# Bias products of the first layer, the adapters and the mix widened from 2 or 4 rows to 128, in a fused 16-step kernel

## The chip, the cores and the metric

The kernel runs on one core of one Trainium2 chip. The metric is the device time of one execution in microseconds (us). Engines are named as in the profile: PE (TensorE matmul), PEld (its weight load), DVE (VectorE), ACT (ScalarE), POOL (GpSimd), SP (SyncE, which issues most DMAs).

## What is computed

The input `x` is 16 matrices of 512 x 512. Four layers follow each other, each added to its input:

```
x = x + L0(x)          # Laplacian along both axes with reflected borders, zX, zY, zR per matrix
x = x + L1(x)          # adapter: z = relu(x @ Wd + bd); y = x + z @ Wu + bu; layernorm(y) * g + b
x = x + L2(x)          # the same form with a second table of adapters
x = x + L3(x)          # h = gelu(x @ W1 + b1); h = ln(h) * g1 + be1          (512 -> 2048)
                       # phi = ln(h @ W2 + b2) * g2 + be2                     (2048 -> 512)
                       # s = (1 - a[l]) * s + a[l] * phi[l], over the 16 matrices l in turn
                       # every fourth l: s = ln(gelu([s, s two steps back] @ Wt + bt)) * gt + bet
```

The adapter of each matrix is picked by an index from a table of 8 (L1) or 10 (L2).

## The kernel before, in words

A matrix is four tiles of 128 rows. Each operand of a product is held as two f16 halves (high part and rest), and a product is three matmuls (high x high, high x rest, rest x high), each with a stationary operand of 128 x 128 and a moving one of 128 x 512. Weights are scaled by `WS` = 256. A bias enters the same PSUM sum as one more matmul: its stationary operand is `ones`, its moving operand holds the high part of the bias in one row and the rest in another, so its contraction runs over 2 rows (`b1r` for the first layer of L3, `btr` for the mix) or 4 rows (`ubs` for an adapter, where two more rows carry the shift of the layernorm).

The program has no loop on the chip. A table `SLOT` gives, for each of the 256 blocks `g` (16 matrices x 4 tiles x 4 blocks of 512 columns of the 2048) and some slots ahead and behind, the events that every engine works off at that place; each engine goes through the same table in the same order. PE does in slot `g`: `up_block(g)` (12 matmuls at line 913 into `hp`, then the bias product at 915), the events of the slot, and `down_block(g - 2)` (12 matmuls at 927 into `phi`). The events on PE are `D` (12 matmuls at 894, the adapter's first product, two per matrix), `U` (the bias product at 959 and three matmuls at 961, the adapter's second product, eight per matrix) and `MX` (the bias product at 973 and 24 matmuls at 978, the mix, four for every fourth matrix). So a matrix takes 16 slots; `U` lies in slots 4 to 7 and 11 to 14 of it, and there its bias product follows that of line 915 directly.

What a block passes through after PE: ACT reads `hp` (Gelu at 555, high part at 547, squares at 561), DVE makes the rest (`hs`, in `hidden`, named `late` in the profile as it lies in that buffer), SP issues a DMA that transposes it to `ht` (`turn_hidden`, 362), and PE reads it two slots later in `down_block`. `up_block(q)` waits for DVE's reading of block q - 2 (`lo_done`). What follows `U`: DVE adds the tile and scales (`adapted`: `y` at line 708, statistics at 710, `y` again), POOL makes the reciprocal deviation (`rstd`, two operations on `tiny`), DVE writes `xr` (`normed`), ACT and DVE split it in `hl` (`turn`), SP issues its transpose (355) for the next product. In slots that have it, POOL and DVE also compute L0 of the next matrix (`lap`). SP issues everything in one order, each with its waits, so a transpose can stand behind loads (`load_vec`, `load_raw`, `load_x`).

Operations of DVE and POOL go through helpers, so most of their rows have the lines 675 (`stt`) and 429 (`tt`); ACT's copies have 547.

At the start POOL sets constants, `ones` among them (lines 519 to 535), before `lap(0, r)`. ACT's copy of the first layer's bias (`b1r`, 659) waits for them and for the bias's load; DVE makes its rest (849). `ubs` is made anew for each adapter by ACT (617, event `UA`) and DVE (768, `UB`), `btr` once (575 and 748, event `B2`).

Of the kernel before, what the change touches and what calls it, by code (L numbers as in the profile page):

```python
# [5 lines left out]
ALU = mybir.AluOpType  # L6
# [3 lines left out]
F16 = mybir.dt.float16  # L10
I32 = mybir.dt.int32

P = 128
L = 16
D = 512
NT = D // P
BK = 128
F = 2048
# [4 lines left out]
WS = 256.0  # L23
# [116 lines left out]
def build(nc, x, zx, zy, zr, id1, id2, alpha, dn_w1, dn_b1, up_w1, up_b1, ln_g1, ln_b1,  # L140
# [6 lines left out]
    with ExitStack() as ctx:  # L147
        def sb(name, shape, dt=F32):
            return ctx.enter_context(nc.sbuf_tensor(name, shape, dt))

        def sem(name):
            return ctx.enter_context(nc.semaphore(name))
# [14 lines left out]
        ws = sb("ws", [P, 2, 2, D], F16)  # L167
        vec = sb("vec", [P, 2, D])
        ubr = sb("ubr", [4, D])
        ubs = sb("ubs", [4, D], F16)  # L170
        y = sb("y", [P, D])
        late = sb("late", [P, 20, D])
        y4 = late[:, 0]
# [9 lines left out]
        crow, g2r, be2r, gtr, betr, abe = (rows[:, n] for n in range(6))  # L183
        la = sb("la", [P, 2, D])
        lh = sb("lh", [P, 2, D])
        b1r = sb("b1r", [2, F], F16)
        btr = sb("btr", [2, D], F16)
        ones = sb("ones", [4, P], F16)
        ident = sb("ident", [2, 2])[:, :]
        cin = sb("cin", [P, 4, L])  # L190
        coef = sb("coef", [P, L, 6])
# [4 lines left out]
        wsm, sgn = tiny[0:4, 3:4], tiny[0:4, 56:57]  # L196
# [11 lines left out]
        s_cin = sem("s_cin")  # L208
        s_small = sem("s_small")
        s_ids = sem("s_ids")  # L210
        s_cst = sem("s_cst")
        s_coef = sem("s_coef")
        s_sig = sem("s_sig")
        s_w1ld = [sem(f"s_w1ld{k}") for k in range(NT)]
# [212 lines left out]
        def _(pool):  # L427
# [75 lines left out]
            def lap(m, r):  # L503
# [9 lines left out]
                if m > 0:  # L513
# [3 lines left out]
                tt(la[:, b], la[:, b], c, ALU.mult, l0q)  # L517

            pool.memset(ident, 0.0).then_inc(s_cst, 1)
            pool.memset(ones[:, :], 1.0).then_inc(s_cst, 1)  # L520
            pool.memset(sgn, WS).then_inc(s_cst, 1)
            pool.memset(nhalf, -0.5).then_inc(s_cst, 1)
            pool.memset(eps, EPS).then_inc(s_cst, 1)
            pool.memset(epsw, WS * WS * EPS).then_inc(s_cst, 1)
            pool.wait_ge(s_cst, 6)
            pool.affine_select(out=ident, in_=ident, compare_op=ALU.not_equal, fill=1.0, base=0,
                               pattern=[[-1, 2]], channel_multiplier=1).then_inc(s_cst, 1)
            pool.affine_select(out=sgn, in_=sgn, compare_op=ALU.is_ge, fill=-WS, base=1,
                               pattern=[[0, 1]], channel_multiplier=-1).then_inc(s_cst, 1)
            pool.wait_ge(s_cst, 8)  # L530
            pool.affine_select(out=wsm, in_=sgn, compare_op=ALU.not_equal, fill=0.0, base=0,
                               pattern=[[0, 1]], channel_multiplier=1).then_inc(s_cst, 1)
            pool.wait_ge(s_cst, 9)
            pool.affine_select(out=wsm, in_=wsm, compare_op=ALU.not_equal, fill=0.0, base=-2,
                               pattern=[[0, 1]], channel_multiplier=1).then_inc(s_cst, 1)
            for r in range(NT):
                lap(0, r)
            for g in sorted(SLOT):
# [6 lines left out]
        def _(act):  # L545
            def copy(out_, in_, done, scale=1.0):
                act.activation(out_, in_, ACT.Copy, scale=scale).then_inc(done, 1)  # L547
# [18 lines left out]
            def event(e):  # L566
                if e[0] == "W2L":
                    load_w2(e[1])
                if e[0] == "W1":
                    k = e[1]  # L570
                    act.wait_ge(s_w1ld[k], 16)
                    copy(w1s[:, 0, k], w1_raw[k], s_w1h, scale=WS)
                if e[0] == "B2":
                    act.wait_ge(s_wtld, 48)
                    copy(btr[:, :], bt_raw, s_btm, scale=wsm[0:2])
                if e[0] == "CE":
                    c = e[1]
                    act.wait_ge(s_csum, 1)
                    copy(w2_raw[c], w2_raw[c], s_gw, scale=bg1[:, c, 1:2])
                if e[0] == "LO":  # L580
                    act.wait_ge(s_cen, e[1] + 1)
                    copy(w2s[:, 0, e[1]], w2_raw[e[1]], s_wsh, scale=WS)
                if e[0] == "WT":
                    h = e[1]
                    act.wait_ge(s_wtld, 16 * (h + 1))
                    act.wait_ge(s_wsl, FC)
                    copy(wts[:, 0, NT * h:NT * h + NT], wt_raw, s_wth, scale=WS)
                if e[0] == "XS":
                    n = e[1]
                    l, j = divmod(n, NT)  # L590
                    act.wait_ge(s_wtl, 2)
                    act.wait_ge(s_bt, 1)
                    wait(act, gst_ld[j % 2], 16 * (nth_mix(n) // 2))
                    copy(xh[:, j % 2], xr[:, l % 2, j], xs_done)
                if e[0] == "CW":
                    w = e[1]
                    act.wait_ge(raw_ld, (w + 1) * 32)
                    wait(act, up_done, w * NT)
                    copy(ws[:, 0], wraw[:, :], wc_hi, scale=WS)
                if e[0] == "D":  # L600
                    _, y_, m = e
                    w, bank = 2 * m + y_, BANK[e]
                    act.wait_ge(dn_done, w + 1)
                    act.wait_ge(vec_ld, (w + 1) * 80)
                    act.activation(fp[:, bank], fp[:, bank], ACT.Relu, bias=dnb, scale=1.0 / WS).then_inc(relu_done, 1)
                    act.wait_ge(relu_done, w + 1)
                    wait(act, up_done, w * NT)
                    copy(zs[:, 0], fp[:, bank], zhi_done)
                if e[0] == "MA":
                    k = nth_mix(e[1])  # L610
                    act.wait_ge(mx_done, k + 1)
                    act.activation(fp[:, 3], fp[:, 3], ACT.Gelu, scale=1.0 / WS).then_inc(mg_done, 1)
                if e[0] == "UA":
                    w = e[1]
                    act.wait_ge(vec_ld, (w + 1) * 80)
                    wait(act, up_done, w * NT)
                    copy(ubs[:, :], ubr[:, :], ubh_done, scale=wsm)
                if e[0] == "AB":
                    l = e[1]
                    act.wait_ge(s_small, 6 * 16)  # L620
                    wait(act, sb_done, l * NT)
                    copy(abe, be2r, ab_done, scale=coef[:, l, 4:5])
                if e[0] == "LP":
                    lap(*e[1:])
# [30 lines left out]
                act.dma_start(w1_raw[k], w1[k * P:(k + 1) * P, :]).then_inc(s_w1ld[k], 16)  # L655
            load_w2(0)
            act.wait_ge(s_b1ld, 16)
            act.wait_ge(s_cst, 10)
            copy(b1r[:, :], b1_raw, s_b1m, scale=wsm[0:2])
            for r in range(NT):  # L660
                lap(0, r)
            act.wait_ge(s_small, 6 * 16)
# [10 lines left out]
        def _(dve):  # L673
            def stt(out_, a, sc, b, op0, op1, done):
                dve.scalar_tensor_tensor(out_, a, sc, b, op0, op1).then_inc(done, 1)  # L675
# [65 lines left out]
            def event(e):  # L741
# [3 lines left out]
                    stt(w1s[:, 1, k], w1_raw[k], WS, w1s[:, 0, k], ALU.mult, ALU.subtract, s_w1l)  # L745
                if e[0] == "B2":
                    dve.wait_ge(s_btm, 1)
                    stt(btr[:, :], bt_raw, WS, btr[:, :], ALU.mult, ALU.subtract, s_bt)
                if e[0] == "CA":
                    dve.wait_ge(s_csum, 1)  # L750
                    dve.tensor_copy(sums, phi[0:2, 0]).then_inc(s_cs, 1)
# [13 lines left out]
                        wts[:, 0, half].rearrange("p k d -> p (k d)"), ALU.mult, ALU.subtract, s_wtl)  # L765
                if e[0] == "UB":
                    dve.wait_ge(ubh_done, e[1] + 1)
                    stt(ubs[:, :], ubr[:, :], sgn, ubs[:, :], ALU.mult, ALU.subtract, ubl_done)
                if e[0] == "CW":
                    w = e[1]  # L770
                    dve.wait_ge(wc_hi, w + 1)
# [74 lines left out]
            dve.tensor_scalar(coef[:, :, 5], coef[:, :, 4], -1.0, 1.0, ALU.mult, ALU.add).then_inc(s_coef, 1)  # L846
            dve.wait_ge(s_coef, 7)
            dve.wait_ge(s_b1m, 1)
            stt(b1r[:, :], b1_raw, WS, b1r[:, :], ALU.mult, ALU.subtract, s_b1)
            dve.wait_ge(xin_ld, 112)  # L850
            for r in range(NT):
                a, c = lh[:, r % 2], xin[:, r + 1]
# [23 lines left out]
        def _(pe):  # L876
# [23 lines left out]
            def up_block(q):  # L900

                n, fc = divmod(q, FB)
                l, j = divmod(n, NT)
                if fc == 0:
                    wait_turn(pe, 2, l, j)
                if q == 0:
                    pe.wait_ge(s_w1l, NT)
                    pe.wait_ge(s_b1, 1)
                wait(pe, lo_done, q - 1)
                cols, h = slice(fc * D, (fc + 1) * D), hp[:, q % 2]  # L910
                for k in range(NT):
                    for u, v in ((0, 0), (0, 1), (1, 0)):
                        pe.matmul(h, x3t[:, u, k, j * P:(j + 1) * P], w1s[:, v, k, cols],  # L913
                                  start=(k == 0 and u == 0 and v == 0), stop=False)
                pe.matmul(h, ones[0:2], b1r[:, cols], start=False, stop=True).then_inc(w1_done, 1)  # L915

            def down_block(q):

# [13 lines left out]
            def event(e):  # L932
# [21 lines left out]
                if e[0] == "U":  # L954
                    _, y_, m, j = e
                    pe.wait_ge(zlo_done, 2 * m + y_ + 1)
                    pe.wait_ge(ubl_done, 2 * m + y_ + 1)
                    bank = take(e)
                    pe.matmul(bank, ones[:, :], ubs[:, :], start=True, stop=False)
                    for u, v in ((0, 0), (0, 1), (1, 0)):  # L960
                        last = pe.matmul(bank, zs[:, u, j * P:(j + 1) * P], ws[:, v, 1], start=False,  # L961
                                         stop=(u == 1))
                    last.then_inc(up_done, 1)
                if e[0] == "MX":
# [5 lines left out]
                        pe.wait_ge(s_wtl, 2)  # L970
                        pe.wait_ge(s_bt, 1)
                    wait(pe, gy_done, nth_mix(n))
                    pe.matmul(fp[:, 3], ones[0:2], btr[:, :], start=True, stop=False)
                    for h in range(2):
                        for k in range(NT):
                            for t, (u, v) in enumerate(((0, 0), (0, 1), (1, 0))):
# [2 lines left out]
                                                 stop=(h == 1 and k == NT - 1 and t == 2))  # L979
                    last.then_inc(mx_done, 1)  # L980

            pe.wait_ge(s_cst, 10)
            for g in sorted(SLOT):
                if 0 <= g < NQ:
                    up_block(g)
# [28 lines left out]
```

## Time and profile before

| | |
|---|---|
| median of 3 runs | 1914.39 us (1913.98 to 1917.01) |
| the profiled execution | 1913.92 us, of which the span from first to last instruction is 1912.2 us |
| mean granted PE clock | 0.977 of full speed |
| busy share of the span | PE 92%, PEld 38%, DVE 71%, ACT 42%, POOL 45% |
| matmuls | 7732, each with its weight load |
| bias products | 256 at line 915, 128 at line 959, 16 at line 973 |

Busy PE counts overlapping matmuls, so it says when PE had work in it, not at what pace; the pace is read from the starts of successive matmuls. The chain of waits is followed back from the last instruction to what released it; idle time of an engine is given with what ended it, and "issue" there means that the profile shows nothing that the engine waited for.

### The profile page before, as it was taken

Reading aid. Unit: us, or ns where it says so; the run is one execution under the profiler, and the core shown is the slowest. Engines: PE = TensorE matmul, PEld = TensorE weight load, DVE = VectorE, ACT = ScalarE, POOL = GpSimd, SP = SyncE. Lnnn points to the kernel's source line nnn. Section 1 sums busy time; section 2 is a strip of 40 time slices with the busy share of each in tenths; the row PEclk is TensorE's granted clock in tenths of the full one; section 3 lists DMA queues with packets and bytes.
Section 4 is the critical chain, followed back from the end, with each engine's and each line's share of the span. In section 5 each row is a group of like instructions: output and inputs, shape, how many; then the busy total and the mean of one; then the engine's idle time right before and its main releaser. Section 6 shows DMA issues by size and latency. Waiting matters only on the chain.

```text
span 1912.2 us, 25246 instructions
## 1 busy us (share of the span) xinstructions
PE 1764.7 (92%) x7732; PEld 724.5 (38%) x7732; DVE 1358.0 (71%) x2026; ACT 796.6 (42%) x1787; POOL 852.1 (45%) x1078
## 2 busy tenths in 40 slices
PE   0638979999999999999999999999999999999996
PEld 0113324434444444444444443434444444444442
DVE  6566776878676787868677786868678686867433
ACT  2144434444444444444444434444444444444331
POOL 3183444545444454535445453545445454543112
PEclk9868989999999999999999999999999999999998
DMA  8415555466646356565645445565645456554321
GB/s 241 116 24 143 110 126 116 101 134 114 140 95 138 83 106 133 106 149 111 140 92 127 99 95 133 110 145 113 141 87 124 95 100 143 111 115 90 77 54 47
DMA packets 568051, 216.21 MB, mean 113 GB/s; under 512 B 520424, under 2 KB 536808, under 8 KB 565226
## 3 DMA queue, kind: packets, MB, share of 16 engines
q1 hardware_dynamic: 565228, 206.21, 50.6%
q10 hardware_dynamic: 2688, 8.39, 1.2%
q8 instruction: 62, 1.02, 0.2%
q14 instruction: 73, 0.60, 0.1%
HBM read 71.91 MB, written 16.78 MB: 46 GB/s over the span
## 4 chain that ended last, share of the span: by engine, by line
PE 59%; DVE 13%; POOL 8%; issue 7%; DMA 6%; SPq 5%; ACT 1%; DVEq 0%; POOLq 0%; ACTq 0%
PE phi L927 22%; PE hp L913 22%; PE fp L978 4%; DMA late<-late 4%; PE fp L894 4%; PE fp L961 4%; POOL tiny L429 3%; PE hp L915 3%; DVE late L675 3%; DVE hl L675 2%; DVE tiny L710 2%; DVE y L675 2%; POOL lh L429 1%; POOL x L429 1%; POOL la L429 1%
## 5 line engine op out<-in xcount | busy, mean ns | idle before, releaser
L913 PE MATMUL hp<-w1s,x3t 128*128 128x512 f16 x3072 | 713.2, 383 | 45.0 <-DVE late L675 37.7
L927 PE MATMUL phi<-w2s,late 128*128 128x512 f16 x3072 | 710.5, 382 | 22.5 <-DMA late<-late 22.3
L429 POOL TENSOR_TENSOR tiny<-tiny 128x1 f32<-128x1 f32 x544 | 271.4, 499 | 907.0 <-DVE tiny L679 646.4
L913 PEld LDWEIGHTS hp<-w1s,x3t 128*128 128x128 f16 x3072 | 301.2, 98 | 416.6 <-DVE late L675 40.6
L927 PEld LDWEIGHTS phi<-w2s,late 128*128 128x128 f16 x3072 | 292.3, 98 | 390.9 <-DMA late<-late 32.1
L555 ACT ACTIVATE hp<-hp 128x512 f32<-128x512 f32 x256 | 148.8, 581 | 490.7 <-PE hp L915 487.4
L675 DVE SCALAR_TENSOR_TENSOR late<-hp,late 128x512 f16<-128x512 f32 x256 | 174.4, 681 | 78.2 <-ACT late L561 78.2
L675 DVE SCALAR_TENSOR_TENSOR xr<-y,tiny,xr 128x512 f32<-128x512 f32 x128 | 173.5, 1356 | 74.2 <-POOL tiny L429 74.2
L547 ACT ACTIVATE hl<-xr 128x512 f16<-128x512 f32 x128 | 80.5, 629 | 337.4 <-DVE xr L675 337.4
L547 ACT ACTIVATE late<-hp 128x512 f16<-128x512 f32 x256 | 152.8, 597 | 43.2 <-DMA late<-late 35.7
L561 ACT ACTIVATE late<-hp 128x512 f16<-128x512 f32 x256 | 151.6, 592 | 0.0
L675 DVE SCALAR_TENSOR_TENSOR y<-fp,xr 128x512 f32<-128x512 f32 x128 | 87.7, 685 | 83.6 <-PE fp L961 83.1
L894 PE MATMUL fp<-ft,ws 128*128 128x512 f16 x384 | 93.5, 396 | 56.0 <-DMA ft<-hl 56.0
L675 DVE SCALAR_TENSOR_TENSOR hl<-xr,hl 128x512 f16<-128x512 f32 x128 | 106.2, 829 | 17.6 <-ACT hl L547 10.5
L675 DVE SCALAR_TENSOR_TENSOR la<-x,coef,la 128x512 f32<-128x512 f32 x64 | 64.6, 1009 | 74.3 <-POOL la L429 74.1
L429 POOL TENSOR_TENSOR lh<-xin 128x510 f32<-128x510 f32 x120 | 114.4, 972 | 2.1 <-DVE x L675 2.1
L961 PE MATMUL fp<-ws,zs 128*128 128x512 f16 x384 | 107.0, 388 | 0.0
L429 POOL TENSOR_TENSOR xr<-x,vec 128x512 f32<-128x512 f32 x64 | 96.5, 1510 | 19.5 <-DMA out<-xr 11.4
L675 DVE SCALAR_TENSOR_TENSOR y<-y,tiny,vec 128x512 f32<-128x512 f32 x128 | 100.9, 788 | 4.7 <-DVE tiny L679 0.2
L675 DVE SCALAR_TENSOR_TENSOR zs<-fp,zs 128x512 f16<-128x512 f32 x32 | 21.9, 686 | 113.9 <-ACT zs L547 113.8
L429 POOL TENSOR_TENSOR xr<-xr,late 128x512 f32<-128x512 f32 x48 | 62.7, 1307 | 85.7 <-DVE late L675 85.7
L915 PE MATMUL hp<-b1r,ones 2*128 2x512 f16 x256 | 98.6, 385 | 0.0
(99 smaller groups left out, 1696.1 us busy)
## 6 DMA issues: line engine op xcount, KB each, us to landing
xin<-in_x SPq DMA_DIRECT2D x16, 1024.0 KB
out<-xr SPq DMA_DIRECT2D x48, 256.0 KB, 2.9
wraw<-in_L_cond_W SPq DMA_DIRECT2D x32, 256.0 KB, 3.0
xin<-in_x SPq DMA_DIRECT2D x32, 252.0 KB
wraw<-in_L_cond_down_w SPq DMA_DIRECT2D x16, 256.0 KB, 2.8
wraw<-in_L_cond_up_w SPq DMA_DIRECT2D x16, 256.0 KB, 3.3
late<-in_L_cond_W ACTq DMA_DIRECT2D x4, 1024.0 KB, 15.6
vec<-in_L_cond_ln_g SPq DMA_DIRECT2D x16, 256.0 KB
```

Source lines behind the costliest of these rows:

```text
L429: pool.tensor_tensor(out_, a, b, op).then_inc(done, 1)
L547: act.activation(out_, in_, ACT.Copy, scale=scale).then_inc(done, 1)
L555: act.activation(h, h, ACT.Gelu, scale=1.0 / WS, accum_out=hst[:, n % 2, 0, fc:fc + 1])\
L561: act.activation(hs[:, b, 1], h, ACT.Square, accum_out=hst[:, n % 2, 1, fc:fc + 1]).then_inc(sq_done, 1)
L675: dve.scalar_tensor_tensor(out_, a, sc, b, op0, op1).then_inc(done, 1)
L710: dve.bn_stats(bn, y[:, :]).then_inc(bnf_done, 1)
L894: last = pe.matmul(out_, lhs(u, a), rhs(v, b), start=(q == 0 and t == 0), stop=(q == n - 1 and t == 2))
L913: pe.matmul(h, x3t[:, u, k, j * P:(j + 1) * P], w1s[:, v, k, cols], start=(k == 0 and u == 0 and v == 0), stop=False)
L915: pe.matmul(h, ones[0:2], b1r[:, cols], start=False, stop=True).then_inc(w1_done, 1)
L927: last = pe.matmul(phi[:, n % 2], ht[:, q % 4, u, k], w2s[:, v, NT * fc + k], start=(fc == 0 and k == 0 and t == 0), stop=(fc == FB - 1 an ...
L961: last = pe.matmul(bank, zs[:, u, j * P:(j + 1) * P], ws[:, v, 1], start=False, stop=(u == 1))
L978: last = pe.matmul(fp[:, 3], left, wts[:, v, NT * h + k], start=False, stop=(h == 1 and k == NT - 1 and t == 2))
```

## The change

The tiles of the three biases and of `ones` get 128 partitions. `ones` becomes two stationary operands side by side: `ones[:, 0]` is one in rows 0 and 1 and zero in the other 126, `ones[:, 1]` is one in rows 0 to 3 and zero in 124. The bias tiles are zeroed once at the start by POOL, and the copies write rows 0 to 1 or 0 to 3 as before. All bias products then contract over 128 rows. POOL gets five more instructions (two memsets of `ones` and `b1r` to zero ahead of the constants, one more memset of ones, two memsets of `ubs` and `btr` after the constants), and ACT waits for the last two ahead of its first copy into `ubs`.

```diff
-        ubs = sb("ubs", [4, D], F16)
+        ubs = sb("ubs", [P, D], F16)
-        b1r = sb("b1r", [2, F], F16)
-        btr = sb("btr", [2, D], F16)
-        ones = sb("ones", [4, P], F16)
+        b1r = sb("b1r", [P, F], F16)
+        btr = sb("btr", [P, D], F16)
+        ones = sb("ones", [P, 2, P], F16)
...
-            pool.memset(ones[:, :], 1.0).then_inc(s_cst, 1)
+            for row in (ones, b1r):
+                pool.memset(row[:], 0.0).then_inc(s_zero, 1)
+            pool.wait_ge(s_zero, 2)
+            pool.memset(ones[0:2, 0], 1.0).then_inc(s_cst, 1)
+            pool.memset(ones[0:4, 1], 1.0).then_inc(s_cst, 1)
...
+            for row in (ubs, btr):
+                pool.memset(row[:], 0.0).then_inc(s_zero, 1)
             for r in range(NT):
                 lap(0, r)
...
                     wait(act, up_done, w * NT)
-                    copy(ubs[:, :], ubr[:, :], ubh_done, scale=wsm)
+                    act.wait_ge(s_zero, 4)
+                    copy(ubs[0:4], ubr[:, :], ubh_done, scale=wsm)
...
-                pe.matmul(h, ones[0:2], b1r[:, cols], start=False, stop=True).then_inc(w1_done, 1)
+                pe.matmul(h, ones[:, 0], b1r[:, cols], start=False, stop=True).then_inc(w1_done, 1)
...
-                    pe.matmul(bank, ones[:, :], ubs[:, :], start=True, stop=False)
+                    pe.matmul(bank, ones[:, 1], ubs[:, :], start=True, stop=False)
...
-                    pe.matmul(fp[:, 3], ones[0:2], btr[:, :], start=True, stop=False)
+                    pe.matmul(fp[:, 3], ones[:, 0], btr[:, :], start=True, stop=False)
```

The copies into `b1r` and `btr` on ACT and DVE name rows 0 to 1 in the same way, and the waits on `s_cst` count one more.

POOL's instructions at the start of the program, where the change adds to them (the list of the kernel before with -, of the change with +; the operands are partitions x elements):

```order
-L520 MEMSET ones 4x128
-L521 MEMSET tiny 4x1
...
+L521 MEMSET ones 128x256
+L521 MEMSET b1r 128x2048
+L523 MEMSET ones 2x128
+L524 MEMSET ones 4x128
+L525 MEMSET tiny 4x1
...
+L541 MEMSET ubs 128x512
+L541 MEMSET btr 128x512
```

The five more instructions all stand before POOL's first operation on the input. On PE, ACT, DVE and SP the order of the instructions is what it was; only the rows that they work on differ.

## Rows read from the trace of the kernel before

**Rows 1.** The page: the chain of waits by engine, shares of the span

```profile
PE 59%; DVE 13%; POOL 8%; issue 7%; DMA 6%; SPq 5%; ACT 1%; DVEq 0%; POOLq 0%; ACTq 0%
```

**Rows 2.** Groups of instructions, PE: shapes, count | busy us, mean ns | idle before, releaser

```profile
L913 PE MATMUL hp<-w1s,x3t 128*128 128x512 f16 x3072 | 713.2, 383 | 45.0 <-DVE late L675 37.7 <-DMA x3t<-hl 7.3
...
L915 PE MATMUL hp<-b1r,ones 2*128 2x512 f16 x256 | 98.6, 385 | 0.0
```

**Rows 3.** Groups of instructions, PEld (the weight loads)

```profile
L913 PEld LDWEIGHTS hp<-w1s,x3t 128*128 128x128 f16 x3072 | 301.2, 98 | 416.6 <-DVE late L675 40.6 <-issue 12.2 <-DMA x3t<-hl 8.2
...
L915 PEld LDWEIGHTS hp<-b1r,ones 2*128 2x128 f16 x256 | 23.3, 91 | 109.1 <-issue 109.1
```

**Rows 4.** Timeline of PE, 792 to 799 us: start, us, what

```profile
792.01 2.75 PE L927 MATMUL phi<-w2s,late 128*128 128x512 f16 x12
794.60 2.75 PE L913 MATMUL hp<-w1s,x3t 128*128 128x512 f16 x12
797.29 0.39 PE L915 MATMUL hp<-b1r,ones 2*128 2x512 f16 x1
797.51 0.38 PE L959 MATMUL fp<-ubs,ones 4*128 4x512 f16 x1
797.82 0.82 PE L961 MATMUL fp<-ws,zs 128*128 128x512 f16 x3
798.48 2.75 PE L927 MATMUL phi<-w2s,late 128*128 128x512 f16 x12
```

**Rows 5.** Timeline of PEld at another such place, 900.1 to 900.8 us

```profile
900.15 0.09 PEld L915 LDWEIGHTS hp<-b1r,ones 2*128 2x128 f16 x1 [0.42 <-issue]
900.16 0.09 PEld L959 LDWEIGHTS fp<-ubs,ones 4*128 4x128 f16 x1
900.68 0.11 PEld L961 LDWEIGHTS fp<-ws,zs 128*128 128x128 f16 x2 [0.43 <-issue]
```

**Rows 6.** The chain of waits in order of time, 808 to 827 us

```profile
817.54 4.26 DMA late<-late
...
821.84 2.76 PE phi L927 x12
```

**Rows 7.** Stretches, line 915's instructions alone: from:to length, busy (count), clock, DMA, GB/s

```profile
281.25:350.50 69.25, 3.85 (x10) 0.90 (x10) 0.96 0.54 127
...
821.84:888.61 66.77, 3.85 (x10) 0.90 (x10) 1.00 0.59 135
...
1361.23:1457.49 96.26, 5.01 (x13) 1.18 (x13) 1.00 0.50 106
602.36:650.65 48.29, 2.31 (x6) 0.55 (x6) 1.00 0.57 130
...
1690.82:1876.31 185.49, 11.18 (x29) 2.64 (x29) 1.00 0.38 79
```

**Rows 8.** Timeline of DVE, 779 to 889 us, the rows of `y` and `xr`

```profile
779.28 0.69 DVE L675 SCALAR_TENSOR_TENSOR y<-fp,xr 128x512 f32<-128x512 f32 x1 [1.50 <-PE fp L961]
...
785.75 0.69 DVE L675 SCALAR_TENSOR_TENSOR y<-fp,xr 128x512 f32<-128x512 f32 x1 [0.38 <-PE fp L961]
...
788.77 1.68 DVE L675 SCALAR_TENSOR_TENSOR xr<-y,tiny,xr 128x512 f32<-128x512 f32 x1 [0.51 <-POOL tiny L429]
...
795.61 0.75 DVE L675 SCALAR_TENSOR_TENSOR xr<-y,tiny,xr 128x512 f32<-128x512 f32 x1 [0.51 <-POOL tiny L429]
...
888.61 0.69 DVE L675 SCALAR_TENSOR_TENSOR y<-fp,xr 128x512 f32<-128x512 f32 x1 [0.35 <-PE fp L961]
```

**Rows 9.** Groups of instructions, DVE, the writing of `xr` after an adapter

```profile
L675 DVE SCALAR_TENSOR_TENSOR xr<-y,tiny,xr 128x512 f32<-128x512 f32 x128 | 173.5, 1356 | 74.2 <-POOL tiny L429 74.2
```

**Rows 10.** Timelines of POOL and ACT at the start, 0.5 to 15 us

```profile
0.84 0.19 POOL L520 MEMSET ones<- 4x128 f16 x1
...
12.58 1.27 POOL L429 TENSOR_TENSOR x<-xin 128x512 f32<-128x512 f32 x1 [10.37 <-DMA xin<-in_x]
...
12.73 2.00 ACT L547 ACTIVATE b1r<-ft,tiny 2x2048 f16<-2x2048 f32 x1 [3.16 <-DMA ft<-in_L_cond_b]
```

More of the change, by code:

```diff
@@ L210, in build @@
         s_ids = sem("s_ids")
-        s_cst = sem("s_cst")
+        s_cst, s_zero = sem("s_cst"), sem("s_zero")
         s_coef = sem("s_coef")
@@ L524, in _ @@
             pool.memset(epsw, WS * WS * EPS).then_inc(s_cst, 1)
-            pool.wait_ge(s_cst, 6)
+            pool.wait_ge(s_cst, 7)
             pool.affine_select(out=ident, in_=ident, compare_op=ALU.not_equal, fill=1.0, base=0,
@@ L529, in _ @@
                                pattern=[[0, 1]], channel_multiplier=-1).then_inc(s_cst, 1)
-            pool.wait_ge(s_cst, 8)
+            pool.wait_ge(s_cst, 9)
             pool.affine_select(out=wsm, in_=sgn, compare_op=ALU.not_equal, fill=0.0, base=0,
                                pattern=[[0, 1]], channel_multiplier=1).then_inc(s_cst, 1)
-            pool.wait_ge(s_cst, 9)
+            pool.wait_ge(s_cst, 10)
             pool.affine_select(out=wsm, in_=wsm, compare_op=ALU.not_equal, fill=0.0, base=-2,
                                pattern=[[0, 1]], channel_multiplier=1).then_inc(s_cst, 1)
+            for row in (ubs, btr):
+                pool.memset(row[:], 0.0).then_inc(s_zero, 1)
             for r in range(NT):
@@ L574, in event @@
                     act.wait_ge(s_wtld, 48)
-                    copy(btr[:, :], bt_raw, s_btm, scale=wsm[0:2])
+                    copy(btr[0:2], bt_raw, s_btm, scale=wsm[0:2])
                 if e[0] == "CE":
@@ L657, in _ @@
             act.wait_ge(s_b1ld, 16)
-            act.wait_ge(s_cst, 10)
-            copy(b1r[:, :], b1_raw, s_b1m, scale=wsm[0:2])
+            act.wait_ge(s_cst, 11)
+            copy(b1r[0:2], b1_raw, s_b1m, scale=wsm[0:2])
             for r in range(NT):
@@ L747, in event @@
                     dve.wait_ge(s_btm, 1)
-                    stt(btr[:, :], bt_raw, WS, btr[:, :], ALU.mult, ALU.subtract, s_bt)
+                    stt(btr[0:2], bt_raw, WS, btr[0:2], ALU.mult, ALU.subtract, s_bt)
                 if e[0] == "CA":
@@ L767, in event @@
                     dve.wait_ge(ubh_done, e[1] + 1)
-                    stt(ubs[:, :], ubr[:, :], sgn, ubs[:, :], ALU.mult, ALU.subtract, ubl_done)
+                    stt(ubs[0:4], ubr[:, :], sgn, ubs[0:4], ALU.mult, ALU.subtract, ubl_done)
                 if e[0] == "CW":
@@ L848, in _ @@
             dve.wait_ge(s_b1m, 1)
-            stt(b1r[:, :], b1_raw, WS, b1r[:, :], ALU.mult, ALU.subtract, s_b1)
+            stt(b1r[0:2], b1_raw, WS, b1r[0:2], ALU.mult, ALU.subtract, s_b1)
             dve.wait_ge(xin_ld, 112)
@@ L980, in event @@
                     last.then_inc(mx_done, 1)
-            pe.wait_ge(s_cst, 10)
+            pe.wait_ge(s_cst, 11)
             for g in sorted(SLOT):
```

## The prediction

> **What bounds the kernel now.** I read the page's chain of waits first: PE holds 59% of it, the rest is DVE, POOL, the issue of DMAs and their flight [rows 1]. So PE is the bound for most of the time, not all of it, and a saving on PE must be weighed against the stretches that PE doesn't hold. The groups come next. A matmul of a bias takes 385 ns against 383 ns for one over 128 rows [rows 2]: by duration nothing is special about it. But PE's matmuls overlap, so the duration isn't the pace. The weight loads tell more: 256 loads of `ones` have 109.1 us of idle before them that nothing explains, while 3072 loads of line 913 have 12.2 us of it [rows 3].
>
> The timeline gives the pace. Twelve products at line 927 take from 792.01 to 794.60, 2.59 us or 0.216 us each. The next twelve, at line 913, take 2.69 us up to the start of the bias product: one step is 0.10 us too long. From line 915 to 959 it is 0.22 us, from 959 to 961 it is 0.31 us: 0.10 us too long again [rows 4]. So the extra time lies at the border between loads over 128 rows and loads over 2 or 4, on both sides, and not between two small ones. The loads say why: that for 959 starts 0.01 us after that for 915, beside the running matmul; that for 961 starts 0.52 us later, with its own matmul and not one matmul ahead, though its operands have long been there [rows 5]. A load is pulled ahead of running matmuls only where it names the same rows as they do; here that is a reading of two kinds of border, and the forecast rests on it.
>
> The price of one group of bias products (915 alone or with 959, or 973 alone): from 792.01 to 798.48 there are 29 matmuls in 6.47 us; at 0.216 us they would take 6.26 us [rows 4]. That is **0.21 us per group**. It counts both borders and a first step after them that is about 0.01 us long.
>
> Then where PE isn't the bound. Once per matrix the chain leaves PE. In the stretch that I followed, it goes from the `U` product that ends at 785.7 through DVE's work on `y` [rows 8], POOL's reciprocals, L0 of the next matrix, DVE's splits and SP's list of issues to the transpose of a hidden block that lands at 821.8, for which PE waits [rows 6]. That takes 36 us, and PE being faster doesn't shorten it.
>
> **The change, part by part.** *128 rows in the bias products.* No matmul is added or taken away and PE's order stays. With all loads over 128 rows I take both borders to close to 0.216 us, as between lines 927 and 913 [rows 4]. The matmul itself: 383 against 385 ns, nothing. Bounds for one group: 0.21 us saved if both borders close; nothing if neither does. A loss per group isn't excluded by a row of a mixed kind, but the 3072 loads of line 913 over 128 rows keep the pace of 0.216 us, so I take 0.21.
>
> The PE clock is granted in full (1.00, its 2.4 GHz level) in the stretches shown but the first, where it is 0.96 [rows 7]; PE has no gap there that the change makes longer by much, so I leave the clock as it is.
>
> *How many groups count.* There are 256 of line 915 (with 120 of 959 directly behind one), 8 of 959 alone at the start, and 11 of 973 alone: 275. Were PE the bound everywhere, that is 57.8 us. I split the chain into stretches that PE holds and counted the groups of line 915 in each, 160 in all, and in each asked how long DVE waits for PE (`y` released by line 961), since DVE's list is rigid: once that wait is used up, DVE is the bound and more speed on PE becomes a wait of PE.
> - Four stretches like 281 to 350 us (10, 9, 10 and 10 groups) [rows 7]. In the second of them DVE waits 1.50 and 0.38 us late in the stretch [rows 8], which is what its 9 groups save (1.9 us). All 39 count: 8.2 us.
> - Three stretches like 822 to 889 us (10, 9 and 9 groups) [rows 7]. There DVE waits only 0.35 us late in the stretch [rows 8], in the other two about as much and nothing. Four groups lie ahead of the first `y`, 0.8 us; with the waits of 0.7 us in sum that makes 1.5 us of the 28 groups' 5.9.
> - Four stretches in which the mix's products fall and DVE has time: 28 groups (13 of them from 1361 to 1457 us) and 6 of line 973: 7.1 us.
> - Three stretches like 602 to 683 us, where DVE last waits at 650.65: 6 groups each up to there [rows 7] and one of line 973: 21, 4.4 us. The 5 behind it in each I leave out.
> - The last stretch, 1691 to 1876 us: 29 groups [rows 7]. No adapters follow in its larger part and DVE has time: 6.1 us.
> - Start and end: 3 groups of line 915 around 150 to 187 us, 2 of line 973 in the last matrix: 1.1 us.
>
> The sum is **28.4 us**. The 96 groups in stretches that PE doesn't hold count nothing; their cover is DVE's list.
>
> *POOL's memsets.* The zeros are 256 + 2048 + 512 + 512 = 3328 elements per partition. By the memset of 128 elements in 0.19 us that is 4.9 us, by an operation on two inputs of 512 elements in 1.27 us it is 8.3 us; nearer is the memset. POOL is idle for 10.37 us ahead of its first operation on the input, which waits for the load [rows 10], and all memsets lie in that idle time: nothing, at either bound. ACT's copy of `b1r` waits 3.16 us for its own load and starts at 12.73 [rows 10]; the constants it needs come after two of the memsets and stay ahead of that. Without that cover the cost would be 5 to 8 us once. ACT's new wait ahead of `ubs` is met some 40 us before it is asked: nothing.
>
> The profiled execution took 1913.9 us, 0.5 us under the median of the runs. 1913.9 - 28.4 = 1885.5, and at the median **1886 us**.
>
> *A rule against the change.* The 2-row loads take 91 ns and the 128-row ones 98 ns [rows 3]: the load's own time hardly depends on the rows. The Trainium skill says so too ("TensorE: Matmul & The Clock Gate", section on LDWEIGHTS): it is the 128 columns that matter, and a load over 32 rows takes as long as one over 128. By that rule alone the padding changes nothing, and the sum would be 1914. The same page, in its Part 3 on packing ("What overlaps and what doesn't"), says that a load overlaps running matmuls only when its row group differs; by it the padded loads would stay exposed. The pace of the 128-row products, 0.216 us with a load in each, speaks against that second rule.
>
> **The rivals.**
> - *The load of `ones` stays exposed.* If the gap belongs to the change of operand from `x3t` to `ones`, or to its small stationary tile, and not to the rows, all stays at 0.31 us per border: 1914 us. Against it: from 915 to 959, also other operands, the step is 0.22 us [rows 4]. Chance 0.04.
> - *DVE gives back more.* Where I count whole stretches, waits of PE grow for transposes and for `hp`, or SP's list comes late. With only the last stretch, start, end and half of the rest left: 7.2 + about 4 = 11 us, 1903 us; I give it 1897 to 1910. For it: DVE's waits of 0.35 us. Chance 0.13.
> - *DVE gives back less.* DVE is busy 71% of the span; if its list starts earlier as PE does, the other 96 groups and those I left out count too: up to 57.8 us, 1857 us; I give it 1857 to 1875. Against it: in its held stretches DVE runs without a wait for PE. Chance 0.18.
> - *Slower: DVE and POOL meet more often.* The write of `xr` takes 1.68 us in one place and 0.75 us in another [rows 8], and POOL works beside it in the long case. The mean of 1.356 us over 128 [rows 9] makes 45 short ones. If PE's lead moves them so that they run beside POOL's work, each costs 0.93 us in a list that now sets the end. From 31 of them on the kernel is no longer faster; all 45 cost 41.9 us: 1914.4 - 28.4 + 41.9 = 1928 us. Against it: POOL's operation is released by the same DVE work, so their meeting hardly depends on PE. Chance 0.04.
>
> **How the numbers follow.** My forecast has 0.61, with 1875 to 1897 as its own range. The range that should hold the time 8 times in 10 takes in half or more of both neighbours on the faster side: 1864 to 1904. A measurement of this kernel tells about 0.2% from no change, 3.8 us. Faster: 0.61 + 0.18 + 0.12 = 0.91; within 0.2%: 0.05 (the exposed load and the weak end of the second rival); slower: 0.04.
>
> **What would show each step.** Right: successive starts of 913, bias product and 927 are 0.216 us apart; the idle "issue" before loads of the bias products falls from 109 us to about that of other lines; a plain block takes 5.4 us. PE's waits for transposes of hidden blocks and for DVE grow, together by some 20 us, and the waits of `y` for PE shrink. Wrong: steps of 0.31 us remain; DVE's groups on `xr` get longer; PE's waits don't grow, or swallow all of it; the first matmul comes later than at 56 us.

## The result, and the profile after

The changed kernel takes 1894.1 us at the median (1892.6 to 1898.0, 4 runs) against 1914.2 us (1913.8 to 1917.0, 4 runs): ratio 0.9895, 95% interval 0.9877 to 0.9913, so 20 us less. Timed again later, in more rounds, the ratio was 0.9883 (0.9868 to 0.9898). The profiled execution took 1893.15 us, with a span of 1891.3 us.

PE's and PEld's groups, in the form of [rows 2, 3]:

```profile
L922 PE MATMUL hp<-b1r,ones 128*128 128x512 f16 x256 | 97.0, 379 | 0.0
...
L922 PEld LDWEIGHTS hp<-b1r,ones 128*128 128x128 f16 x256 | 25.1, 98 | 30.4 <-issue 0.4
```

The idle time before the loads of `ones` fell from 109.1 us, all of it "issue" [rows 3], to 30.4 us, of which 0.4 us is named "issue". The timeline of PE in a block with an adapter's product, to be laid beside [rows 4]:

```profile
786.19 2.75 PE L920 MATMUL hp<-w1s,x3t 128*128 128x512 f16 x12
788.78 0.38 PE L922 MATMUL hp<-b1r,ones 128*128 128x512 f16 x1
788.99 0.38 PE L966 MATMUL fp<-ubs,ones 128*128 128x512 f16 x1
789.21 0.81 PE L968 MATMUL fp<-ws,zs 128*128 128x512 f16 x3
789.86 2.75 PE L934 MATMUL phi<-w2s,late 128*128 128x512 f16 x12
```

786.19 to 788.78 is 2.59 us for twelve steps (2.69 before), and the steps after it are 0.21, 0.22 and, over three, 0.65 us: no border is left. (A border is a place where loads of two kinds follow each other.) The loads now run one matmul ahead through the whole group (788.78 and 788.99 for lines 966 and 968, each at the start of the matmul before its own; compare [rows 5]):

```profile
788.56 0.10 PEld L922 LDWEIGHTS hp<-b1r,ones 128*128 128x128 f16 x1
788.78 0.10 PEld L966 LDWEIGHTS fp<-ubs,ones 128*128 128x128 f16 x1
788.99 0.53 PEld L968 LDWEIGHTS fp<-ws,zs 128*128 128x128 f16 x3
```

What PE gained there it partly waits for elsewhere. PE's waits before and after, same view of the two kernels:

```profile
PE hp L913 <- DVE late L675: 37.7, 9, 25.1
PE phi L927 <- DMA late<-late: 22.3, 19, 4.8
```

```profile
PE hp L920 <- DVE late L682: 46.2, 19, 25.9
PE phi L934 <- DMA late<-late: 39.3, 27, 5.6
```

The columns are the time in all, the times, and the longest. These two waits grew by 25.5 us together, where the prediction had some 20, and DVE's waits of `y` for PE shrank from 83.1 to 68.2 us. And the chain of waits by engine, to be laid beside [rows 1]:

```profile
PE 42%; DVE 23%; POOL 12%; issue 11%; DMA 6%; SPq 3%; ACT 3%; DVEq 0%; POOLq 0%; ACTq 0%
```

PE held 59% of the chain and holds 42%; DVE went from 13% to 23%, POOL from 8% to 12%.

To put numbers on it I took the starts of all 7732 matmuls of a profile and subtracted 0.216 us from each step from one start to the next. Steps of up to 0.34 us are pace, longer ones are waits; the steps of 0.43 us at PE's half clock are among the waits:

| profile | pace above 0.216 us, in sum | waits, in sum | of them behind 170 us | span |
|---|---|---|---|---|
| before | 54.0 us | 124.2 us | 51.4 us | 1912.2 us |
| after | 0.7 us | 157.8 us | 84.0 us | 1891.3 us |
| after, in the second timing | 0.6 us | 154.3 us | 79.9 us | 1888.8 us |

53 us came off PE's pace; in the first timing 34 us came back as waits, 33 of them behind the first 170 us.

### The profile page after: what moved, and what is told of

Same layout as the page of the kernel before. It is cut to its first block, busy times and chain, and to the rows that moved or that the text cites. A ratio compares the mean times of both kernels' runs of the same rounds, so it can differ in the third digit from the quotient of the medians.

```text
span 1891.3 us, 25252 instructions
## 1 busy us (share of the span) xinstructions
PE 1717.2 (91%) x7732; PEld 756.0 (40%) x7732; DVE 1357.8 (72%) x2026; ACT 793.7 (42%) x1787; POOL 854.9 (45%) x1083
## 4 chain that ended last, share of the span: by engine, by line
PE 42%; DVE 23%; POOL 12%; issue 11%; DMA 6%; SPq 3%; ACT 3%; DVEq 0%; POOLq 0%; ACTq 0%
PE hp L920 16%; PE phi L934 15%; POOL tiny L429 5%; DMA late<-late 4%; DVE late L682 4%; PE fp L985 4%; DVE tiny L717 3%; DVE y L682 3%; DVE hl L682 3%; PE fp L901 3%; DVE xr L682 3%; POOL lh L429 2%; PE fp L968 2%; POOL x L429 2%; POOL la L429 2%
## 5 line engine op out<-in xcount | busy, mean ns | idle before, releaser
L934 PEld LDWEIGHTS phi<-w2s,late 128*128 128x128 f16 x3072 | 299.1, 98 | 416.7 <-DMA late<-late 58.8
L682 DVE SCALAR_TENSOR_TENSOR xr<-y,tiny,xr 128x512 f32<-128x512 f32 x128 | 173.5, 1356 | 74.2 <-POOL tiny L429 74.2
L682 DVE SCALAR_TENSOR_TENSOR y<-fp,xr 128x512 f32<-128x512 f32 x128 | 87.7, 685 | 68.5 <-PE fp L968 68.2
L682 DVE SCALAR_TENSOR_TENSOR hl<-xr,hl 128x512 f16<-128x512 f32 x128 | 106.2, 830 | 17.6 <-ACT hl L553 10.5
L922 PE MATMUL hp<-b1r,ones 128*128 128x512 f16 x256 | 97.0, 379 | 0.0
```

The lines of the kernel that those rows point to most:

```text
L922: pe.matmul(h, ones[:, 0], b1r[:, cols], start=False, stop=True).then_inc(w1_done, 1)
L934: last = pe.matmul(phi[:, n % 2], ht[:, q % 4, u, k], w2s[:, v, NT * fc + k], start=(fc == 0 and k == 0 and t == 0), stop=(fc == FB - 1 an ...
```

## The experiments

**One product alone.** Only the first layer's bias keeps its 128 rows:

```diff
-        ubs = sb("ubs", [P, D], F16)
+        ubs = sb("ubs", [4, D], F16)
-        btr = sb("btr", [P, D], F16)
+        btr = sb("btr", [2, D], F16)
...
-                    pe.matmul(bank, ones[:, 1], ubs[:, :], start=True, stop=False)
+                    pe.matmul(bank, ones[0:4, 1], ubs[:, :], start=True, stop=False)
...
-                    pe.matmul(fp[:, 3], ones[:, 0], btr[:, :], start=True, stop=False)
+                    pe.matmul(fp[:, 3], ones[0:2, 0], btr[:, :], start=True, stop=False)
```

> Only the product of the first layer's bias gets 128 rows; the adapters' and the mix's keep 4 and 2. If the price lies at the border between loads over 128 rows and loads over few, the borders of the 136 plain blocks close (0.216 us per step), and in the 120 blocks with an adapter's product they only move: first-layer bias to adapter bias 0.31 us, adapter bias to line 968 0.31 us, 0.20 us per group as before. PE saves about 136 x 0.21 = 29 us of its own time, and with the share that came through in the full change (20 of 58) the time is 1904 us (1900 to 1908). If the price belonged to each bias product by itself, the step behind the padded product would be 0.216 us in every block, and the time nearer 1900 us.

1911.6 us against 1921.2 us of the kernel before on that chip, ratio 0.9958 (0.9941 to 0.9974): 9 to 10 us, as expected (by the ratio 1906 us where the kernel before takes 1914.2). Its timeline of PE has one kind of block beside the other:

```profile
787.00 2.75 PE L920 MATMUL hp<-w1s,x3t 128*128 128x512 f16 x12
789.60 0.38 PE L922 MATMUL hp<-b1r,ones 128*128 128x512 f16 x1
789.91 0.39 PE L966 MATMUL fp<-ubs,ones 4*128 4x512 f16 x1
790.22 0.82 PE L968 MATMUL fp<-ws,zs 128*128 128x512 f16 x3
...
799.94 2.75 PE L920 MATMUL hp<-w1s,x3t 128*128 128x512 f16 x12
802.53 0.38 PE L922 MATMUL hp<-b1r,ones 128*128 128x512 f16 x1
802.74 2.75 PE L934 MATMUL phi<-w2s,late 128*128 128x512 f16 x12
```

In the plain block the step behind the padded product is 0.21 us. In the other it is 0.31 us, and the next one too, though the padded product is the same: the price belongs to the border and moved with it. The pace above 0.216 us sums to 28.8 us, half of 54.0.

**DVE relieved, in both kernels.** Statistics and L0's two operations on DVE over half the columns:

```diff
-                    dve.bn_stats(bn, y[:, :]).then_inc(bnf_done, 1)
+                    dve.bn_stats(bn, y[:, 0:256]).then_inc(bnf_done, 1)
...
-                    dve.bn_stats(bnp, y4).then_inc(bnp_done, 1)
+                    dve.bn_stats(bnp, y4[:, 0:256]).then_inc(bnp_done, 1)
...
-                a, b = la[:, r % 2], lh[:, r % 2]
-                stt(a, x1[:, r], coef[:, m, 3:4], a, ALU.mult, ALU.add, l0s)
+                half = slice(0, D // 2)
+                a, b = la[:, r % 2, half], lh[:, r % 2, half]
+                stt(a, x1[:, r, half], coef[:, m, 3:4], a, ALU.mult, ALU.add, l0s)
...
-                stt(x1[:, r], b, coef[:, m, 2:3], a, ALU.mult, ALU.add, l0x)
+                stt(x1[:, r, half], b, coef[:, m, 2:3], a, ALU.mult, ALU.add, l0x)
```

> The changed kernel with less work on DVE: the statistics of the adapters' and of phi's layernorm are taken over 256 of 512 columns, and DVE's two operations of L0 work on 256 of 512 columns, so the output is not the reference's there. That takes some 5 us per matrix from DVE's list and nothing from PE, SP or the DMAs. If DVE's list holds back what PE no longer needs, PE's waits shrink and the time falls by 20 to 30 us more, to 1864 to 1874. If SP's list and the transposes' flight hold it back, it falls by under 6 us, to 1888 or more.

> The same relief of DVE (statistics and L0 over half the columns) on the kernel before. By the first theory PE is the bound there with the borders in its way, so the relief gives only what PE waited for, some 10 to 15 us (1899 to 1904), and the gap between this and the relieved changed kernel grows from 20 to 30 to 45 us. By the rival (SP and transposes) the gap stays at 20 us.

The relieved changed kernel: 1858.4 us, ratio 0.9671 (0.9655 to 0.9687). The relieved kernel before: 1895.6 us, ratio 0.9867 (0.9850 to 0.9883). Between the two lie 37.2 us, where the padding alone gives 20 to 23. So DVE's list held back a good part of the rest: of 54.9 us less in PE's pace 37.2 us arrive in this pair. Not all of it: behind 170 us PE still waits 49.6 us in place of 33.3, and its waits for transposes of hidden blocks grow from 16.2 to 28.8 us in this pair too. The relief of the kernel before gave 25.5 us, twice what I expected, so DVE held more of that one too. The chain of waits of the relieved changed kernel is PE's again:

```profile
PE 63%; DVE 10%; POOL 9%; issue 7%; DMA 6%; SPq 3%; ACT 2%; DVEq 0%; POOLq 0%; ACTq 0%
```

**One operation moved on DVE.** In every slot the rest of the hidden block is made before `xr` is written, so that it fills the wait for POOL's reciprocal:

```diff
             for g in sorted(SLOT):
+                if 0 <= g - 1 < NQ:
+                    hidden(g - 1)
                 for e in SLOT.get(g - 1, ()):
                     normed(e)
                 for e in SLOT.get(g - 1, ()):
                     bottleneck(e)
-                if 0 <= g - 1 < NQ:
-                    hidden(g - 1)
```

> The changed kernel, with one thing moved on DVE: the rest of the hidden block (late<-hp) is made ahead of the write of xr, and not behind it, so it fills the 0.5 us in which DVE waits for POOL's reciprocal. All work is kept. If DVE's list is the bound, 0.5 us for each of 8 writes per matrix, 4 us per matrix where it holds, come back: 1870 to 1882. If the later xr or its transpose is what the rest waits for, the time stays within 4 us of 1894 or rises.

> The kernel before with the same move on DVE (late<-hp ahead of the write of xr), bias products as they were. Relieved of half-width work, the kernel before gained 25.5 us, so DVE had held it there too. The move gave the changed kernel 0.9783 / 0.9895 = 0.9887 of its time. If both changes only lift DVE's and PE's sides of the same waits, the move alone gives less on the kernel before, 8 to 16 us (ratio 0.992 to 0.996), and padding is worth more with it than without: 25 to 33 us. If the two are independent, the move gives 21 us here too, ratio 0.989.

On the changed kernel: 1878.9 us, ratio 0.9783 (0.9767 to 0.9799). On the kernel before: 1906.9 us, ratio 0.9929 (0.9912 to 0.9945). The starts of `y` in three slots that follow each other and in which DVE is the bound, in the changed kernel without and with the move:

```profile
777.54 0.69 DVE L682 SCALAR_TENSOR_TENSOR y<-fp,xr 128x512 f32<-128x512 f32 x1 [0.17 <-PE fp L968]
784.39 0.69 DVE L682 SCALAR_TENSOR_TENSOR y<-fp,xr 128x512 f32<-128x512 f32 x1
791.78 0.68 DVE L682 SCALAR_TENSOR_TENSOR y<-fp,xr 128x512 f32<-128x512 f32 x1
```

```profile
771.77 0.69 DVE L682 SCALAR_TENSOR_TENSOR y<-fp,xr 128x512 f32<-128x512 f32 x1 [0.16 <-PE fp L968]
778.03 0.69 DVE L682 SCALAR_TENSOR_TENSOR y<-fp,xr 128x512 f32<-128x512 f32 x1
784.82 0.68 DVE L682 SCALAR_TENSOR_TENSOR y<-fp,xr 128x512 f32<-128x512 f32 x1
```

The slots take 6.85 and 7.39 us without the move and 6.26 and 6.79 us with it: 0.6 us less each. DVE's waits over the whole kernel, again without and with the move:

```profile
DVE xr L682 <- POOL tiny L429: 74.2, 128, 3.2
```

```profile
DVE late L682 <- ACT late L567: 155.5, 45, 9.4
...
DVE xr L682 <- POOL tiny L429: 11.3, 8, 3.2
```

128 waits of 0.5 us and more became 8, but the sums alone don't show a gain: DVE now waits more for ACT, for the high part of the hidden block (74.0 us without the move, 155.5 us with it) and for that of `hl` (10.5 and 62.7 us behind `xr`), and a little more for POOL in L0 (74.0 and 82.6 us). The gain is in the slots that DVE holds: in the two above the wait of 0.51 us for POOL is gone and no other has come in its place. By ratios, padding is worth 1.05% alone and 0.9783 / 0.9929 = 0.9853, 1.5% or 28 us, with the move; the move is worth 0.7% alone and 1.1% with padding. They aren't independent, by little more than the intervals: 0.9895 x 0.9929 = 0.9825 would be the ratio if they were, and 0.9783 was measured.

**The load of the next matrix, three slots later,** on top of the move:

```diff
-    at(5 if m == 2 else 1, ("LX", m))
+    at(5 if m == 2 else 4, ("LX", m))
```

> The changed kernel with the move on DVE, and SP issues the load of the next matrix three slots later (slot 4 of a matrix in place of 1), away from the slots in which SP also has vector loads and most transposes. All work is kept. What PE still waits for there is the transposes of hidden blocks, 28 us behind the start. If SP's list and the load beside it delay them, about half goes: 8 to 15 us under the run with the move alone, ratio to before 0.971 to 0.975. If DVE still sets their time, nothing (0.978), or a later load costs L0 time (0.98 and more).

1871.8 us, ratio 0.9740 (0.9720 to 0.9761), and on another chip, in more rounds and with the changed kernel beside it:

> The changed kernel with the move on DVE and the later load, timed more often: ratio to before 0.974 (0.972 to 0.976), some 30 us under the changed kernel on the same chip. If it doesn't hold on another chip, the ratio comes out at 0.978 or more.

> The changed kernel once more, beside the next one on the same chip: ratio to before 0.9895 within its interval (0.9877 to 0.9913), on any chip.

1867.95 us, ratio 0.9749 (0.9736 to 0.9762), against 1892.9 us, ratio 0.9883, of the changed kernel: 25 us less, where I expected some 30, and 48 us less than the kernel before. It is the fastest that does all the work. The gain over the move alone is 6 to 8 us by ratio, at the lower edge of what I expected or under it, and its cause isn't shown: PE's waits for transposes of hidden blocks should have halved and stood at 32.0 us in 15 waits in the first of the two timings (below) and 28.7 us in 14 in the second, against 33.2 us in 20 with the move alone.

```profile
PE hp L920 <- DVE late L682: 38.3, 12, 25.5
PE phi L934 <- DMA late<-late: 32.0, 15, 5.9
```

**Which rows make a border.** In the changed kernel the number of rows was set for each bias product (first layer, adapters, mix) by slices such as `ones[0:64, 0], b1r[0:64, cols]`; the rows left out hold zeros, so nothing is lost. Each of these four kernels was timed in one execution, so the steps in their timelines count here and not their times.

> The changed kernel with 64 rows in the products of the first layer's and the adapters' bias and 96 in that of the mix; all rows left out hold zeros. If a load is pulled ahead only where it names the same rows as the running matmul, all borders are back: 0.31 us from 128 to 64 rows and back, 0.22 us from 64 to 64, 0.31 us around the 96 rows of the mix, and the time is that of the kernel before. If only very small loads are at a disadvantage, the steps are 0.216 us and the time is that of the changed kernel.

> The changed kernel with 97 of 128 rows in the product of the first layer's bias, 128 in the others. If rows count in groups of 32, 97 rows touch all four groups and the steps stay at 0.216 us. If the exact number must be the same, they are 0.31 us on both sides.

> 65 rows for the first layer's bias, 64 for the adapters', 128 for the mix's. With 96 and 97 rows the steps were 0.216 to 0.220 us and with 64 rows 0.31 us, so neither the same number of rows nor the same groups of 32 is the condition. If it is more than 64 rows, a plain block's steps are 0.216 to 0.22 us with 65 rows, and only the border from 65 to 64 and that from 64 to 128 are 0.31 us. If 96 is the least, 65 rows cost 0.31 us too.

> 64 rows for the first layer's bias, 32 for the adapters', 128 for the mix's. Loads of 2 and 4 rows follow each other at 0.226 us, and 64 and 64 too. If up to 32, up to 64 and more than 64 rows are three kinds, the step from 64 to 32 rows is 0.31 us; if all that is not over 64 rows is one kind, it is 0.22 us.

With 64, 64 and 96 rows, 1917.0 us against 1921.9 us of the kernel before there; PE, a block with an adapter's product and, below, one with the mix's:

```profile
794.90 2.75 PE L920 MATMUL hp<-w1s,x3t 128*128 128x512 f16 x12
797.58 0.39 PE L922 MATMUL hp<-b1r,ones 64*128 64x512 f16 x1
797.81 0.38 PE L966 MATMUL fp<-ubs,ones 64*128 64x512 f16 x1
798.12 0.82 PE L968 MATMUL fp<-ws,zs 128*128 128x512 f16 x3
```

```profile
576.39 0.82 PE L968 MATMUL fp<-ws,zs 128*128 128x512 f16 x3
577.05 0.38 PE L980 MATMUL fp<-btr,ones 96*128 96x512 f16 x1
577.27 5.34 PE L985 MATMUL fp<-wts,late 128*128 128x512 f16 x24
```

The borders are back around 64 rows (2.68 us for twelve steps, then 0.23 us from 64 to 64, 0.31 us to 128). Around 96 rows there is none (three steps in 0.66 us, then 0.22 us). So neither half of my expectation held: it isn't the same number of rows that counts, and not the same groups of 32 either (96 rows are three of them, 128 are four). With 97 rows, 1898.5 us, there is no border. With 65 and 64 rows, 1907.8 us:

```profile
793.73 0.38 PE L922 MATMUL hp<-b1r,ones 65*128 65x512 f16 x1
794.04 0.39 PE L966 MATMUL fp<-ubs,ones 64*128 64x512 f16 x1
794.36 0.82 PE L968 MATMUL fp<-ws,zs 128*128 128x512 f16 x3
...
797.61 2.75 PE L920 MATMUL hp<-w1s,x3t 128*128 128x512 f16 x12
800.20 0.38 PE L922 MATMUL hp<-b1r,ones 65*128 65x512 f16 x1
800.42 2.75 PE L934 MATMUL phi<-w2s,late 128*128 128x512 f16 x12
```

From 128 to 65 rows and back all steps are 0.22 us; from 65 to 64, one row less, 0.31 us. With 64 and 32 rows, 1919.6 us, where the kernel before took 1915.9 us:

```profile
797.92 0.39 PE L922 MATMUL hp<-b1r,ones 64*128 64x512 f16 x1
798.24 0.39 PE L966 MATMUL fp<-ubs,ones 32*128 32x512 f16 x1
798.56 0.82 PE L968 MATMUL fp<-ws,zs 128*128 128x512 f16 x3
```

64 to 32 is a border too, 0.32 us. These numbers of rows fit three kinds: up to 32 (2, 4, 32), 64, and more than 64 (65, 96, 97, 128). A step within a kind is 0.22 to 0.23 us, one between kinds 0.31 to 0.32 us. Two things are not shown: no kernel had 32 rows next to 2 or 4, so that these are one kind is taken from the fit, and no number from 5 to 31 or from 33 to 63 was tried.

The Trainium skill has this ("TensorEngine Tiling (Array Packing)", Available Configurations and Key Properties): the array works in tiles of 32, 64 or 128 rows, and changing the mode drains the engine. The steps in all runs here agree, and put the price at 0.10 us per change of kind for matmuls of 512 columns; that it is a drain, no trace here shows. By the Trainium skill (the same page, When to Use Tiling) row tiling is for a contraction of up to 64, so 65 rows belong to the full array, as they were found to.

## Why the prediction was right, and where its sum was off

- *Price of a group, 0.21 us:* right. All borders closed; pace above 0.216 us went from 54.0 to 0.7 us (57.8 us were forecast if every group counted; some borders lay behind waits).
- *What makes a border:* the prediction said that a load is pulled ahead only where it names the same rows. As a rule it is wrong: 96 and 97 beside 128 rows have no border, and 4 rows behind 2, at 0.22 us in [rows 4], had none already. For 2 or 4 rows beside 128 it gives what was found, and the forecast needed no more. What counts is the kind, up to 32, 64 or more than 64 rows, as far as tried.
- *The Trainium skill's rule that the rows of a load don't matter* ("TensorE: Matmul & The Clock Gate", section on LDWEIGHTS): the traces agree for the load's own time, 91 to 98 ns with 2, 96 or 128 rows. The step to the next matmul isn't set by that time alone: it is 0.31 us at a border and 0.22 us elsewhere.
- *How many groups count:* the step that was off, 28.4 us forecast and 20.9 us found in the spans. The time by which each stretch of the chain shrank, from the first whole block that starts in it to the first in the next, the same blocks before and after:

| stretches | forecast | measured |
|---|---|---|
| four like 281 to 350 us | 8.2 us | 5.0 us |
| three like 822 to 889 us | 1.5 us | -0.4 us |
| four with the mix's products | 7.1 us | 3.2 us |
| three like 602 to 683 us | 4.4 us | 4.3 us |
| the last, from 1691 us | 6.1 us | 6.0 us |
| start and end | 1.1 us | 2.9 us |

The stretches are measured up to the next one, so with the part that PE doesn't hold; another choice of the block moves some 2 us between the first two rows and the start. The shortfall lies in the first three rows, 9.0 us of it; the start gave 1.8 us more than forecast. I took DVE's waits for `y` as slack that PE could use to the full. In the stretch from 727 us, where DVE had waited 1.50 and 0.38 us [rows 8], it still waits 0.28 and 0.17 us after the change, because PE itself now stops within it, for a transpose at 751.2 and for DVE at 759.4 us (0.3 us in sum), and the part that DVE holds got 0.5 us longer (36.1 to 36.6 us). So the saving of that stretch was used up in more than one place, and 1.0 us of its 1.9 us arrived.
- *A term that the prediction left at nothing:* PE's clock. In the first profile of the changed kernel it fell to its 1.2 GHz level in places where it had not before, at 242, 392 and 918 us, each time behind a step of 2.3 to 2.8 us. There PE waits 2.12 us at 917 us, and the twelve matmuls behind it take 4.1 us and not 2.6:

```profile
914.58 0.38 PE L922 MATMUL hp<-b1r,ones 128*128 128x512 f16 x1
917.08 4.32 PE L934 MATMUL phi<-w2s,late 128*128 128x512 f16 x12 [2.12 <-DMA late<-late]
921.19 0.98 PE L920 MATMUL hp<-w1s,x3t 128*128 128x512 f16 x3
```

```profile
911.50:916.50 5.00, 2.98 (x13) 1.19 (x13) 3.98 (x9) 4.32 (x10) 0.74 (x2) 1.00 0.99 171
918.10:921.50 3.40, 3.40 (x10) 1.18 (x8) 3.26 (x6) 1.40 (x4) 2.47 (x4) 0.50 0.99 320
```

(the window view; the last three columns are granted clock, DMA share and GB/s). Behind 170 us the clock stood at 0.5 for 35.2 us against 28.7 us before, and 65 steps took 0.40 to 0.45 us against 44: 21 more at 0.21 us are 4.4 us. The changed kernel's profile in the second timing has 25.8 us and 43 such steps, no more than the kernel before, and its time is no longer (1890.65 against 1893.15 us). So the clock can have cost this one execution some 4 us, but it doesn't explain the shortfall of the medians.
- *POOL's memsets:* right, hidden; they are done at 5.4 us, and POOL's first operation on the input comes at 12.89 us, after 7.50 us of idle time ([rows 10] had 12.58 and 10.37). The one of 2048 elements took 1.81 us, those of 512 elements 0.52 and 0.51 us, that of 256 elements 0.32 us: 3.2 us in sum, under both bounds.

```profile
1.09 1.81 POOL L521 MEMSET b1r<- 128x2048 f16 x1
...
4.88 0.51 POOL L541 MEMSET btr<- 128x512 f16 x1
12.89 1.26 POOL L429 TENSOR_TENSOR x<-xin 128x512 f32<-128x512 f32 x1 [7.50 <-DMA xin<-in_x]
```

- *The rivals:* that DVE gives back more was the nearer one; the time lies between it and the forecast, within the forecast's own range. That DVE gives back less is out, as less than 28.4 us came. The exposed load is out too: the padded loads start beside the running matmul (788.78 and 788.99 us above). And DVE and POOL don't meet more often: the mean of the write of `xr` is 1356 ns before and after.

## What to carry to other kernels

Look at the steps between starts of successive matmuls, not at their durations: a product over few rows (2 to 64 here) among full ones costs two borders, 0.10 us each here, and rows of zeros up to 65 or more take that away and leave the pace at 0.216 to 0.220 us. Then ask who waits next: of 53 us taken off PE, 20 arrived, and in the pair with less work on DVE 37 of 55. Moving one operation of DVE into a wait of 0.5 us that recurs 128 times gave some 20 us more by ratio on the changed kernel and some 14 on the kernel before, and made the first change worth 28 us.

## What the runs showed of the hardware

- A change between loads over up to 32 (2, 4 and 32 tried), 64, and more than 64 rows adds 0.10 us between two matmuls of 512 columns; loads of one kind follow at 0.216 to 0.23 us, a load over 65, 96 or 97 rows beside 128 at 0.216 to 0.220 us.
- PE's clock is not the same in every execution of one kernel: behind 170 us it stood at its 1.2 GHz level for 35.2 us in one profile of the changed kernel and for 25.8 us in another.
- The kernel before took 1914, 1921, 1922 and 1916 us at the median in the four timings, the last three on three different chips, so ratios to it are compared above and not times.
